# Layer 0's stretch ends with the selection, and matmuls without use stand between its steps

## What was changed

A stretch of layer 0 has 38 points instead of 44. The turns and products with the values that would stand past point 37 (unit 6's product, unit 7's turn and product) are emitted at the first points of the next stretch, as `(e, p + POINTS0)`, and the end of the cross attention moves from points 0 to 6 to points 6 to 12 (Z2 = 6). The last sequence's feed-forward moves accordingly, as do the steps of layers 1 to 3 that are interleaved with layer 0's last points. In stretches 1 to 4 `kept_busy`, called three times in a point, issues 6 matmuls (KEPT) of the identity with itself into a bank of the scores, which nobody reads: at the points ahead of point 6 (but for stretch 1), at the third and fourth point of units 0 to 6, and at points 34 to 37. From point 6 on it waits until ScalarE has copied the scores that were in the bank.

```diff
-        POINTS0 = max(TOP + 28 + Z_TURN + 3, Z_NORM[-1] + 1)
+        POINTS0 = Z_NORM[-1] + 1
+        assert TOP + 32 <= POINTS0 and TOP + 28 + Z_TURN + 3 <= POINTS0 + Z2 and Z2 + 7 <= TOP + Z_TURN
...
-            if FRONT_AT <= p < FRONT_AT + 16:
+            if p >= FRONT_AT:
...
-        for p in range(LEAD):
+        STEPS += [(1, -2, q) for q in range(48 + POINTS0 - FRONT_AT, POINTS)]
+        for p in range(Z2 + LEAD):
...
-            STEPS += [(1, -1, q) for q in range(*(A_FROM + (POINTS - A_FROM) * k // LEAD for k in (p, p + 1)))]
+            if p >= Z2:
+                STEPS += [(1, -1, q) for q in range(*(A_FROM + (POINTS - A_FROM) * (p - Z2 + k) // LEAD
+                                                      for k in range(2)))]
...
-                    if s == B and p == POINTS0 - 1:
+                    if s == B + 1 and p == 0:
...
-                    if s == B + 1 and p == 0:
...
-                    if s == B + 1 and p == LEAD - 4:
+                    if s == B + 1 and p == Z2 + LEAD - 4:
...
-                    if s == B + 1 and p == LEAD - 2:
+                    if s == B + 1 and p == Z2 + LEAD - 2:
...
-                    if s == B + 1 and p == LEAD - 1:
+                    if s == B + 1 and p == Z2 + LEAD - 1:
...
-                    if seq(c) and p == 0:
+                    if seq(c) and p == Z2:
...
-                    if p == 0:
+                    if p == Z2:
...
-                    if p == 3:
+                    if p == Z2 + 3:
...
-                    if p == 4:
+                    if p == Z2 + 4:
...
-                        if p == TOP + 4 * u + Z_TURN + 1:
+                for c_, q in ((c, p), (e, p + POINTS0)):
+                    for u in range(8):
+                        if seq(c_) and q == TOP + 4 * u + Z_TURN + 1:
+                            n = 8 * c_ + u
...
+            def selected_turned(c, u):
+
+                n = 8 * c + u
+                pe.wait_ge(S["t_pw"], n + 1)
+                if n:
+                    pe.wait_ge(S["t_p"], n)
+                if u == 0 and c:
+                    pe.wait_ge(S["z2_x"], c)
+                for h in range(8):
+                    ins = t_.transpose(PS[0:NC, BANK_T[h // 4], P * (h % 4):P * (h % 4) + P],
+                                       W2[:, u % 2, h, :], ident[:, :])
+                ins.then_inc(S["t_pT"], 1)
+
+            def selected_values(c, u):
+
+                n = 8 * c + u
+                t, part = divmod(u, 2)
+                pe.wait_ge(S["t_p"], n + 1)
+                if u == 0:
+                    pe.wait_ge(S["z_kv"], 2 * c + 2)
+                    if c:
+                        pe.wait_ge(S["z_u2"], c)
+                for h in range(8):
+                    hd = 8 * part + h
+                    i, jj = h % 2, h // 2
+                    g = hd % 4
+                    ins = mm(PS[32 * g:32 * g + 32, BANK_U[hd // 4 % 2], P * t:P * t + P],
+                             VX[0:NC, 32 * hd:32 * hd + 32],
+                             PC[0:NC, 512 * i + P * jj:512 * i + P * jj + P],
+                             start=u == 0, stop=u == 7, skip_group_check=True)
+                ins.then_inc(S["t_pv"], 1)
+
+            def kept_busy(s, p):
+
+                k, phase = divmod(p - TOP, 4)
+                if not 1 <= s <= B or (s == 1 and k < 0) or (0 <= k < 7 and phase < 2):
+                    return
+                if p >= TOP:
+                    pe.wait_ge(S["t_sx"], 8 * (s - 1) + min(k + 2, 8))
+                for r in range(KEPT):
+                    mm(PS[:, BANK_S[0], 0:P], identb[:, :], identb[:, :])
+
...
+                kept_busy(s, p)
...
-                    if p == 1:
+                    if p == Z2 + 1:
...
-                    if p == 3:
+                    if p == Z2 + 3:
...
-                    if p == 4:
+                    if p == Z2 + 4:
...
-                    if p == 5:
+                    if p == Z2 + 5:
...
-                        if p == TOP + 4 * u + Z_TURN:
-                            pe.wait_ge(S["t_pw"], n + 1)
-                            if n:
-                                pe.wait_ge(S["t_p"], n)
-                            if u == 0 and c:
-                                pe.wait_ge(S["z2_x"], c)
-                            for h in range(8):
-                                ins = t_.transpose(PS[0:NC, BANK_T[h // 4], P * (h % 4):P * (h % 4) + P],
-                                                   W2[:, u % 2, h, :], ident[:, :])
-                            ins.then_inc(S["t_pT"], 1)
-                        if p == TOP + 4 * u + Z_TURN + 2:
-                            t, part = divmod(u, 2)
-                            pe.wait_ge(S["t_p"], n + 1)
-                            if u == 0:
-                                pe.wait_ge(S["z_kv"], 2 * c + 2)
-                                if c:
-                                    pe.wait_ge(S["z_u2"], c)
-                            for h in range(8):
-                                hd = 8 * part + h
-                                i, jj = h % 2, h // 2
-                                g = hd % 4
-                                ins = mm(PS[32 * g:32 * g + 32, BANK_U[hd // 4 % 2], P * t:P * t + P],
-                                         VX[0:NC, 32 * hd:32 * hd + 32],
-                                         PC[0:NC, 512 * i + P * jj:512 * i + P * jj + P],
-                                         start=u == 0, stop=u == 7, skip_group_check=True)
-                            ins.then_inc(S["t_pv"], 1)
+                for c_, q in ((c, p), (e, p + POINTS0)):
+                    for u in range(8):
+                        if seq(c_) and q == TOP + 4 * u + Z_TURN:
+                            selected_turned(c_, u)
+                        if seq(c_) and q == TOP + 4 * u + Z_TURN + 2:
+                            selected_values(c_, u)
+                kept_busy(s, p)
...
+                kept_busy(s, p)
...
-                    if p == 2:
+                    if p == Z2 + 2:
...
-                    if p == 6:
+                    if p == Z2 + 6:
...
+Z2 = 6
...
+KEPT = 6
...
-FRONT_AT = 26
+FRONT_AT = 25
...
-FF_AT = {4: ((0, 0), (1, 8), (2, 16)), 5: ((3, 7),)}
+FF_AT = {4: ((0, 0), (1, 8), (2, 16)), 5: ((3, 13),)}
```

## The computation

```python
def _L0_xcond_ref(x, mod, context, ...):
    h = _ln(x) * (1 + sc_msa) + sh_msa
    h = _self_attn(h, w_qkv, b_qkv, w_so, b_so)      # windows of 64, rolled by 32
    x = x + h * g_msa
    h = _ln(x) * (1 + sc_mca) + sh_mca
    h = _topk_cross_attn(h, context, w_q, b_q, w_kv, b_kv, w_co, b_co)
    x = x + h * g_mca
    h = _ln(x) * (1 + sc_mlp) + sh_mlp
    h = _swiglu(h, w_m1, b_m1, w_m2, b_m2)
    return x + h * g_mlp

def _topk_cross_attn(h, ctx, w_q, b_q, w_kv, b_kv, w_co, b_co):
    ...
    scores = jnp.einsum('bqhd,bkhd->bhqk', q, k) / jnp.sqrt(jnp.float32(D)).astype(h.dtype)
    top_s, top_i = jax.lax.top_k(scores, TOPK)       # TOPK = 16 of 77
    attn = jax.nn.softmax(top_s, axis=-1)
    vg = jnp.take_along_axis(v_bh[:, :, None, :, :], top_i[..., None], axis=3)
    o = jnp.einsum('bhqk,bhqkd->bqhd', attn, vg).reshape(B, L, C)
    return o @ w_co + b_co
```

## Where the time went without the edit

| | |
|---|---|
| median of 3 runs | 1709.98 us (1709.16 to 1716.8) |
| profiled execution | 1714.28 us, span 1711.4 us |
| TensorE (PE) busy | 1392.0 us, 81% |
| VectorE (DVE) busy | 1122.9 us, 66% |
| ScalarE (ACT) busy | 924.8 us, 54% |
| mean granted TensorE clock | 0.868 |

### Its profile

The page is one execution under the profiler, slowest core; times in us unless marked ns, Lnnn a source line. Parts: engine busy times, 40 slices in busy tenths (PEclk is TensorE's granted clock), DMA queues, the critical chain, the costliest instruction groups (busy, mean ns, idle before and its releaser), DMA issues.

```text
span 1711.4 us, 29528 instructions
## 1 busy us (share of the span) xinstructions
PE 1392.0 (81%) x10550; PEld 617.7 (36%) x10550; DVE 1122.9 (66%) x4007; ACT 924.8 (54%) x1711; POOL 520.7 (30%) x654
## 2 busy tenths in 40 slices
PE   4555667666756899999999999999999999998856
PEld 3333445453332333333333333333333333333322
DVE  2467878684676777867667677777777777773231
ACT  0114445443541365566666666666676767676623
POOL 3153333333264605041414141414141413201010
PEclk9665556567866999999999999999999999999966
DMA  6341203101001101111212121212121121201010
GB/s 219 38 76 27 39 14 40 19 10 17 1 18 34 44 6 48 17 44 20 40 24 41 24 40 25 39 26 38 28 35 30 31 34 29 36 9 24 12 27 6
DMA packets 62770, 56.90 MB, mean 33 GB/s; under 512 B 25523, under 2 KB 57907, under 8 KB 62152
## 3 DMA queue, kind: packets, MB, share of 16 engines
q1 hardware_dynamic: 48272, 36.68, 12.6%
q0 software_dynamic: 13248, 14.08, 4.3%
q10 hardware_dynamic: 1104, 4.26, 0.7%
HBM read 9.06 MB, written 1.05 MB: 6 GB/s over the span
## 4 chain that ended last, share of the span: by engine, by line
PE 46%; DVE 14%; issue 11%; ACT 5%; POOL 2%; DMA 1%; SPq 0%; POOLq 0%; DVEq 0%; ACTq 0%
PE PS L1055 42%; DVE minus_max L1755 4%; PE PS L1115 4%; DVE out_normed L1735 1%; ACT probs L825 1%; DVE stats L1723 1%; DVE ctx_keys_stacked L1752 1%; ACT hidden L832 1%; DVE cross_minus_max L1930 1%; ACT out_channels L813 1%; POOL rstd L593 1%; DVE x_state L1741 1%; DVE room L1882 1%; DMA room<-room 0%; DVE mv L1728 0%
## 5 line engine op out<-in xcount | busy, mean ns | idle before, releaser
L825 ACT ACTIVATE probs<-PS 128x512 f32<-128x512 f32 x768 | 450.1, 595 | 300.7 <-PE PS L1055 293.8
L1755 DVE TENSOR_REDUCE minus_max<-PS 128x1 f32<-128x512 f32 x512 | 347.5, 687 | 184.8 <-PE PS L1055 182.4
L1055 PE MATMUL PS<-probs,values 128*32 128x256 f32 (+1 forms) x4096 | 274.5, 366 | 1.2 <-ACT probs L889 1.2
L593 POOL TENSOR_TENSOR rstd<-ve,minus_half 128x4 f32<-128x4 f32 x48 | 49.3, 1027 | 715.5 <-DVE ve L1730 715.3
L1752 DVE CUSTOM_DVE_ANT_0 ctx_keys_stacked<-PS,self_bias 128x512 bf16<-128x512 f32 x256 | 171.9, 689 | 93.0 <-PE PS L1055 91.2
L1055 PE MATMUL PS<-room 128*128 128x512 bf16 (+1 forms) x392 | 144.0, 382 | 5.2 <-DVE minus_max L1755 2.6
L832 ACT ACTIVATE hidden<-PS 77x512 f32<-77x512 f32 x192 | 111.8, 592 | 56.2 <-PE PS L1055 56.1
L1055 PEld LDWEIGHTS PS<-probs,values 128*32 128x32 f32 (+1 forms) x4096 | 86.2, 120 | 142.4 <-issue 84.3
L1055 PE MATMUL PS<-out_channels,weights 128*128 128x512 f32 x184 | 106.6, 693 | 16.8 <-ACT out_channels L813 9.6
L1055 PE MATMUL PS<-k_stacked,q_stacked 48*64 48x64 bf16 (+1 forms) x704 | 88.3, 282 | 36.3 <-issue 11.1
L1930 DVE TENSOR_REDUCE cross_minus_max<-PS 128x4 f32<-128x308 f32 x192 | 89.6, 473 | 34.1 <-PE PS L1055 30.8
(11 more groups left out here) (220 smaller groups left out, 2424.0 us busy)
## 6 DMA issues: line engine op xcount, KB each, us to landing
room<-room SPq DMA_DIRECT2D x96, 64.0 KB
room<-qk_parts SPq DMA_DIRECT2D x144, 32.0 KB
k_stacked<-qk_parts POOLq DMA_DIRECT2D x144, 32.0 KB, 3.4
room<-qk_parts POOLq DMA_DIRECT2D x144, 32.0 KB, 3.3
weights<-in_wpack ACTq DMA_DIRECT2D x1, 3200.0 KB
q_stacked<-qk_parts SPq DMA_DIRECT2D x48, 64.0 KB
k_stacked<-qk_parts SPq DMA_DIRECT2D x48, 64.0 KB
room<-out_rows SPq DMA_DIRECT2D x48, 64.0 KB
```

The lines of the kernel that those rows point to most:

```text
L593: g.tensor_tensor(rstd_[:, :], ve_[:, :], mhalf[:, :], ALU.pow).then_inc(done, 1)
L825: a_.activation(GP[:, 4 * (grp % 2) + p % 4, :], PS[:, EXP_BANK["b_exp", u], :], ACT.Exp).then_inc(S["b_exp"], 1)
L1055: return t_.matmul(o, a, m, start=start, stop=stop, **kw)
L1755: v.tensor_reduce(mneg[:, t, 2 * j + i:2 * j + i + 1], PS[:, MAX_BANK["a_used", 64 * n + a], :], AX.X, ALU.max, negate=True).then_inc(S["a ...
```

## On the chip

The kernel now needs 0.82% more time.

The changed kernel takes 1722.1 us (median of 6 runs, 1721.32 to 1728.56) against 1708.19 us for the kernel before in the same comparison: a ratio of 1.0082, 95% interval 1.0064 to 1.0100, slower by about 14 us. The profiled execution took 1724.31 us, its span 1722.5 us, its mean granted clock 0.917. It lies 2.2 us above its median, the profiled execution of the kernel before 6.1 us above, so the two traces are only 10 us apart where the medians are 14.

A forecast was written before the change was run, and what follows sets the result against it. In layer 0's middle stretches neither VectorE nor TensorE was held full; they hand steps back and forth. Boundary 14 us plus faster clock 20 us, less 8 us for delayed steps, gave 26 us: 1684 us, range 1655 to 1722.

The forecast's parts named there:

- The boundary: Between layer 0's selections: most of VectorE's 6.6 us wait returns, less some 3 us for useless matmuls; 14 us in four stretches.
- The clock: Inside layer 0's stretches: useless matmuls make the clock faster, so VectorE idles less; 5 us in each of four, 20 us.
- useful steps delayed by useless ones: Inside layer 0's stretches: useless matmuls hold up useful steps; 2 us lost in each of four stretches.
- The strongest way to the other side: In layer 0 the clock stays near half, TensorE needs 99 us for an 87 us stretch: about 1740 us; slower, chance 0.21.
- the prediction's estimate: Useless 128-column matmuls in layer 0: 0.1 us each at the low clock, half at the high; 43 or 22 us a stretch.

## Looking back

### Why the prediction was wrong

Forecast were 1684 us, and the kernel came out 0.82% slower (1722.1 against 1708.2 us). The sum gained 14 us at the boundaries between selections and 12 us inside the stretches (20 us by the clock, less 8 us for delays). In the traces the three boundaries gave back 12.7 us, but the first three stretches lost 24.7 us inside.

**The main cause, which no term of the sum held: the order of two copies on ScalarE.** The diff moves ScalarE's copy of the turned selection weights out of the loop over units, behind it. At a point that has both, ScalarE now first copies the next scores, for which it waits until TensorE has made them and VectorE has released their buffer, and only then the turned weights, on which TensorE's products wait. With that order put back and nothing else, the changed kernel took 1697.8 us (ratio to the kernel before 0.9917, 0.9897 to 0.9937), 28 us less by the ratios. With that order alone put into the kernel before, it took 1720.3 us (1.0067, 1.0041 to 1.0092). TensorE's wait ahead of one unit's products went from 1.03 to 1.70 us there; in the first three stretches these waits summed to 23.5 us before, 42.2 us with the new order alone, 29.4 us in the changed kernel and 9.5 us in it with the old order. The sum shows the wait, not the time: it was 38.1 us in the changed kernel without the useless matmuls, which took 1711.6 us. TensorE then reaches the window attention's output late, and VectorE, which takes its steps in order, stands with the selection behind that: 14.7 us before, 21.4 us with the new order alone, 28.6 us in the changed kernel, 6.8 us in it with the old order.

The prediction took the moved code as one that changes where the last two units stand, and put the rest at nothing without a reason; it changed ScalarE's order in five units of eight. That each engine has an instruction stream of its own and that engines meet only in semaphores is what the Trainium skill says ("Trainium Architecture — The Big Picture", "Inside one NeuronCore"). The trace agrees: TensorE was done with one turn at 190.3 us, ScalarE, in its own stream, first copied the scores and began the copy of the turned weights at 193.0 us, and TensorE stood 1.70 us for it.

**The boundary, forecast at 14 us (VectorE's wait of 6.6 us, less 3 us for useless matmuls, in four stretches): right in mechanism; its size in the changed kernel came out by luck.** The wait of 6.6 us at the first boundary is gone. From the last mark of one selection to the first maximum of the next, two boundaries came out 6.9 and 8.2 us shorter in the changed kernel, more than the 3.6 us forecast for each, but the third came out longer (29.3 us against 26.9 us), and the prediction had counted four. At the third stands the feed-forward of the first sequence: VectorE waits for GpSimd's deviation for up to 10.5 us before and 9.9 us after, which the change leaves as it was.

The shorter stretch alone, with no useless matmuls and the old order, took 1700.8 us (0.9945, 0.9924 to 0.9966): about 9 us gained, where four waits of 6.6 us would have been 26. Its three boundaries came out 15 us shorter in all. But the end of the cross attention now stands in the selection, and units 0 and 1 of the second and third took 20.9 and 15.6 us there in place of 19.0 and 13.4: a part of what the boundary gave back is work that moved.

**The clock, forecast at 20 us less 8 us for useful steps delayed by useless ones: the sum of the two was mis-sized.** The granted clock between 128 and 510 us rose from 0.62 to 0.83, and TensorE's useful busy time fell by 80 us. In the kernel before, the useless matmuls alone left the time at 1710.2 us (1.0003, 0.9980 to 1.0026). On the shorter stretch in the old order they took it from 0.9945 to 0.9917 of the kernel before, about 5 us, with intervals that overlap. So in ScalarE's old order clock and delay together gave 0 to 5 us, not 12; in the changed kernel, with the new order, the useless matmuls cost 15 us (1.0082 less 0.9996 without them). A faster TensorE shortens only what waits for it: selection units 2 and 3 of the first three stretches take 6.2 us each in the kernel before, in the changed one and in the changed one with the old order, whatever the clock. That activity releases the clock is what the Trainium skill says ("TensorE: Matmul & The Clock Gate", "What's actually happening"); the trace agrees (0.62 to 0.83), but a released clock is not yet time.

**The strongest way to the other side was named with the wrong mechanism.** It had the clock stay near half under the useless matmuls, and 1740 us. The clock rose, and the kernel was slower all the same.

**What stays open.** The new order costs 28 us with the useless matmuls (1.0082 less 0.9917) but 8.7 us without them (0.9996 less 0.9945), so the two make each other worse. The useless matmuls from point 20 on are those that count: leaving them out brought the changed kernel to 0.9994, as much as leaving out all. One part can be read from the traces. Behind one wait of 1.70 us the changed kernel runs at the low clock for a while, and 24 useless matmuls take 2.74 us; with the old order, after a wait of 0.71 us, the same 24 take 1.51 us. First the changed kernel, then the one with the old order, each with a window of 6 us just behind such products (us, busy time and count of each engine, clock, DMA share, GB/s; the clock is the third number from the end) and rows of TensorE's timeline:

```profile
184.00:190.00 6.00, 6.00 (x103) 5.53 (x96) 1.45 (x13) 2.37 (x9) 1.18 (x1) 0.51 0.58 88
...
186.17 2.74 PE L1061 MATMUL PS<-identb 128*128 128x128 bf16 x24
...
196.08 1.17 PE L1061 MATMUL PS<-identb 128*128 128x128 bf16 x18
```
```profile
177.50:183.50 6.00, 5.54 (x186) 4.96 (x180) 5.05 (x42) 3.43 (x11) 3.26 (x2) 1.00 0.60 76
...
178.58 1.51 PE L1061 MATMUL PS<-identb 128*128 128x128 bf16 x24
```

TensorE is busy all the time in the one (6.00 us, 103 matmuls) at a clock of 0.51, and for 5.54 us in the other (186 matmuls) at 1.00. But the clock does not fall at each such wait: behind the changed kernel's next wait of 1.70 us, up to 194.07, 18 useless matmuls took 1.17 us (65 ns each), as in the kernel with the old order. How much of the 19 us between 28 and 8.7 is the clock, and how much the longer queue between the turn and the copy, no run here separates. The new order with useless matmuls in stretches of 44 points was not tried, nor was the moved end of the cross attention apart from the shorter stretch.

### What to carry to other kernels

When code is moved out of a loop or into a helper, list each engine's instructions in order before and after: two independent instructions that change places are a change of their own, here worth 11 us alone and 28 us in company. Let an engine that serves two consumers first do the work whose input is ready and whose consumer waits; one that can wait long should come last. Raise the clock only for steps that something waits for, and try the parts of a combined change singly: here the shorter stretch gained 9 us, the useless matmuls nothing by themselves, and an unnamed third part lost more than both gave.

### What the runs showed of the hardware

A useless 128-column bf16 matmul with its weight load came close to the prediction's estimate of 100 ns at the low clock and 50 ns at the high one. From the start of the first of 24 in a row to the start of the matmul behind them it took 2.53 us at the low clock (186.17 to 188.70 us, 105 ns each) and 1.35 us at the high one (178.58 to 179.93 us, 56 ns each). For back-to-back matmuls the Trainium skill ("TensorE: Matmul & The Clock Gate", "Wait — 56ns, not 53.3ns?") states 55.6 and 106.7 ns from start to start at 128 columns; the trace agrees within 2%. That the estimate for the low clock was so close is partly luck: a quarter of a 512-column matmul, 95 ns, went into it, but those matmuls ran between 580 and 919 us, where the granted clock was 0.99.
